# Attention loop rebuilt: values product a head behind in 64-query halves, projections moved by SP DMAs, the mask off TensorE

## The diff under test

- The values product of a step is made one step later, from one of two buffers of probabilities. Each block of 128 queries is split in two halves of 64, whose outputs lie on partitions 0 to 63 and 64 to 127; the moving operand has 66 columns where it had 96, and is read straight from the projected values.
- ScalarE and VectorE write the high and low parts of a projection as one 128-partition tile each (qk_hi, qk_lo), and six DMAs on SP's queue bring them to the four operands.
- The mask products are gone. VectorE adds the mask inside the reduction of the diagonal chunks, and GpSimd clears the upper triangle of the eight diagonal blocks of probabilities.
- Maxima are turned in two halves. The loop over heads is unrolled. After the last step the values product of the last head follows by itself.

```diff
+      def move_parts(n):
+          b = n % B
+          low, high = slice(0, DK), slice(DK, P)
+          sp.wait_ge(qk_hi_ready, 2 * n + 2)
+          if n >= B:
+              sp.wait_ge(scores_done, (n - B) * NS + NS)
+          sp.dma_start(query_hh[b][low, :].bitcast(F32), qk_hi[low, :].bitcast(F32)).then_inc(rows_moved[b], 16)
+          sp.dma_start(query_hh[b][high, :].bitcast(F32), qk_hi[low, :].bitcast(F32)).then_inc(rows_moved[b], 16)
+          sp.dma_start(key_hl[b][low, :].bitcast(F32), qk_hi[high, :].bitcast(F32)).then_inc(rows_moved[b], 16)
+          sp.dma_start(key_h1[b][low, :].bitcast(F32), qk_hi[high, :].bitcast(F32)).then_inc(scores_moved[b], 16)
+          sp.wait_ge(qk_lo_ready, 2 * n + 2)
+          sp.dma_start(key_hl[b][high, :].bitcast(F32), qk_lo[high, :].bitcast(F32)).then_inc(rows_moved[b], 16)
+          sp.dma_start(query_lm[b][low, :].bitcast(F32), qk_lo[low, :].bitcast(F32)).then_inc(scores_moved[b], 16)
...
+      def mask_probs(n, diagonal):
+          for c in diagonal:
+              block = p_t[n % 2][:, s_first[c]:s_first[c] + P]
+              pool.wait_ge(probs_ready, n * NS + c + 1)
+              pool.affine_select(block, block, pattern=[[1, P]], compare_op=ALU.is_ge, fill=no_share, base=0, channel_multiplier=-1).then_inc(probs_masked, 1)
...
+      def high_parts(n, c):
           cols = slice(HALF * c, HALF * (c + 1))
           act.wait_ge(qk_done, n * 2 + c + 1)
+          if n and c == 0:
+              act.wait_ge(rows_moved[(n - 1) % B], ((n - 1) // B + 1) * 64)
+              act.wait_ge(scores_moved[(n - 1) % B], ((n - 1) // B + 1) * 32)
+          act.activation(qk_hi[:, cols], pj[c][:], ACT.Identity, bias=b_heads[:, n // B:n // B + 1]).then_inc(qk_hi_ready, 1)
+      def exp_head(n):
           for c, (half, i, first, width) in enumerate(s_chunks):
+              if c == 0 and n >= 2:
+                  act.wait_ge(pv_done, n - 1)
               act.wait_ge(scores_done, n * NS + c + 1)
               before = max(FAST - width, 0)
+              act.activation(p_t[n % 2][:, s_first[c]:s_first[c] + width], st[c % 2][:, before:before + width], ACT.Exp, scale=DK ** -0.5).then_inc(probs_ready, 1)
+              if c < 2 and n + 2 < HEADS:
+                  high_parts(n + 2, c)
...
+      def low_parts(n, c):
+          cols = slice(HALF * c, HALF * (c + 1))
+          dve.wait_ge(qk_hi_ready, n * 2 + c + 1)
+          if n and c == 0:
+              dve.wait_ge(rows_moved[(n - 1) % B], ((n - 1) // B + 1) * 64)
+              dve.wait_ge(scores_moved[(n - 1) % B], ((n - 1) // B + 1) * 32)
+          dve.scalar_tensor_tensor(out=qk_lo[:, cols], in0=pj[c][:], scalar=b_heads[:, n // B:n // B + 1], in1=qk_hi[:, cols], op0=ALU.add, op1=ALU.subtract).then_inc(qk_lo_ready, 1)
...
+              if P * j >= HALF * c and P * j < HALF * c + width:
+                  if n or m:
+                      dve.wait_ge(rows_used, n * NM + m)
+                  dve.tensor_tensor_reduce(masked_rows[:, 0:width], sm[m % 2][:, 0:width], mask_w[:, HALF - width:], 1.0, -3.0e38, ALU.add, ALU.max, to).then_inc(rows_used, 1)
+              else:
+                  dve.tensor_reduce(to, sm[m % 2][:, 0:width], AX.X, ALU.max).then_inc(rows_used, 1)
...
+      def vector_step(n):
+          if n + 1 < HEADS:
+              maxima(n + 1, 0, 1)
+          if n >= 2:
+              divide(n - 2, 1)
+          if n + 1 < HEADS:
+              maxima(n + 1, 1, 2)
+          if n + 2 < HEADS:
+              low_parts(n + 2, 0)
+          if n + 1 < HEADS:
+              maxima(n + 1, 2, 3)
+          if n + 2 < HEADS:
+              low_parts(n + 2, 1)
+          if n + 1 < HEADS:
+              maxima(n + 1, 3, 6)
+              max_rows(n + 1, 0)
+              maxima(n + 1, 6, NM)
+          if n >= 1:
+              divide(n - 1, 0)
+          if n + 1 < HEADS:
+              max_rows(n + 1, 1)
...
+      def project(n, c):
+          if n:
+              pe.wait_ge(qk_lo_ready, n * 2 + c - 1)
+          if n >= 2 and c == 0:
+              pe.wait_ge(max_row_ready[0], n - 1)
+          if n >= 2 and n % B == 0 and c == 0:
+              pe.wait_ge(w_head_split, n + 2)
+          x = slice(n % B * L + HALF * c, n % B * L + HALF * (c + 1))
           product3(pj[c][:], (w_head_hi[:], w_head_lo[:]), (ln_hi[:, x], ln_lo[:, x])).then_inc(qk_done, 1)
+      def score_rows(n, m):
...
+              pe.wait_ge(rows_moved[b], (n // B + 1) * 64)
+          if m == 0 and n:
+              pe.wait_ge(max_row_ready[1], n)
+          if m == 1 and n or m >= 2:
               pe.wait_ge(rows_used, n * NM + m - 1)
           cols = max(width, FAST)
+          pe.matmul(sm[m % 2][:, 0:cols], query_hh[b][:, P * j:P * (j + 1)], key_hl[b][:, HALF * c:HALF * c + cols], start=True, stop=True).then_inc(rows_done, 1)
...
+      def scores(n, c):
+          b = n % B
           half, i, first, width = s_chunks[c]
           if c == 0:
+              pe.wait_ge(max_row_ready[0], n + 1)
+              pe.wait_ge(scores_moved[b], (n // B + 1) * 32)
+          if c == QT:
+              pe.wait_ge(max_row_ready[1], n + 1)
+          if n or c >= 2:
               pe.wait_ge(probs_ready, n * NS + c - 1)
           before = max(FAST - width, 0)
+          to = st[c % 2][:, 0:before + width]
           keys, queries = slice(P * i, P * (i + 1)), slice(first - before, first + width)
           pe.matmul(to, key_h1[b][:, keys], query_lm[b][:, queries], start=True, stop=False)
+          pe.matmul(to, key_hl[b][:, keys], query_hh[b][:, queries], start=False, stop=True).then_inc(scores_done, 1)
...
+      def weigh(n, first, end):
+          b, hd = n % B, n // B
+          pe.wait_ge(probs_masked, (n + 1) * TB)
+          if n and first == 0:
+              pe.wait_ge(o_ready, 2 * n)
+          for j in range(first, end):
+              half = j // QT
+              for i in range(j + 1):
+                  c = chunk_of[half, i]
+                  at = s_first[c] + P * j - s_chunks[c][2]
+                  for rows in (0, DK):
+                      mm = pe.matmul(pv[half][rows:rows + DK, VW * (j % QT):VW * (j % QT + 1)], p_t[n % 2][:, at + rows:at + rows + DK], v_all[:, b * TB + i, hd // 2, VW * (hd % 2):VW * (hd % 2 + 1)], start=(i == 0), stop=(i == j))
+          if end == TB:
+              mm.then_inc(pv_done, 1)
...
+      def tensor_step(n):
           def rows(m):
+              if n + 1 < HEADS:
+                  score_rows(n + 1, m)
+          def weighed(first, end):
+              if n:
+                  weigh(n - 1, first, end)
+          if n + 2 < HEADS:
+              project(n + 2, 0)
           rows(0)
+          if n + 2 < HEADS:
+              project(n + 2, 1)
+          scores(n, 0)
           rows(1)
+          scores(n, 1)
+          scores(n, 2)
+          rows(2)
+          scores(n, 3)
+          weighed(0, 5)
+          rows(3)
+          scores(n, 4)
+          rows(4)
+          scores(n, 5)
           rows(5)
+          scores(n, 6)
+          if n + 1 < HEADS:
+              turn_maxima(n + 1, 0)
+          scores(n, 7)
+          rows(6)
+          scores(n, 8)
+          rows(7)
+          scores(n, 9)
+          weighed(5, 7)
+          rows(8)
+          scores(n, 10)
+          rows(9)
+          scores(n, 11)
+          rows(10)
+          rows(11)
+          weighed(7, TB)
+          if n + 1 < HEADS:
+              turn_maxima(n + 1, 1)
...
+      for n in range(HEADS):
+          tensor_step(n)
+      weigh(HEADS - 1, 0, TB)
```

More of the change, by code:

```diff
@@ L25 @@
 SEL_K = VOCAB_AT + VOCAB
-VW = 96
-MAX_AT = 64
-MAX_END = MAX_AT + TB
+VW = 66
+MAX_AT = (64, 96)
+QT = 4
+HEADS = B * H
 NEG = -1.0e9
@@ L137, in tower @@
         arena_r = sb("arena_r", [P, 8 * L], F32R)
[L140 to L143, removed]
+        p_t = [part(4608 * i, s_first[NS]) for i in range(2)]
+        v_all = part(9216, NT, H // 2, 2 * VW)
+        mask_w = part(17664, HALF)
+        masked_rows = part(18176, HALF)
         query_hh = [arena_r[:, L * i:L * (i + 1)] for i in range(0, 2)]
@@ L149, in tower @@
         key_h1 = [arena_r[:, L * i:L * (i + 1)] for i in range(6, 8)]
[L151 to L167, removed]
+        o_t = [part(20480 + 512 * i, HALF) for i in range(2)]
+        tok_sel = part(0, B * L)
+        tok_tab = part(2048, D)
+        seen = part(2176, VOCAB, NFR, rows=slice(0, N_FFT))
+        re_sq = part(2720, VOCAB * NFR, rows=slice(0, N_FREQ))
+        im_sq = part(3264, VOCAB * NFR, rows=slice(0, N_FREQ))
+        mag = part(3808, VOCAB, NFR, rows=slice(0, N_FREQ))
+        proj_w = part(4352, VOCAB, D_STFT, rows=slice(0, N_FREQ))
+        proj_b = part(4992, D_STFT, rows=slice(0, NFR))
+        dft64 = part(5056, 2, N_FREQ, rows=slice(0, N_FFT))
+        w_v = part(8064, H * DK)
+        b_v = part(8576, 4, P)
+        ids_i = part(5824, B * L, rows=slice(VOCAB_AT, SEL_K)).bitcast(I32)
+        frames_i = part(7872, NFR, rows=slice(0, N_FFT)).bitcast(I32)
         vocab_row = sb("vocab_row", [N_FFT, VOCAB])
@@ L399, in _ @@
```

(226 more changed lines are left out.)

130 lines of the change are left out of this document (28 added, 102 removed).

## What the kernel has to compute

```python
qkv = x @ W_in + b_in                                  # 512 -> 8 heads x (q, k, v) x 64
attn = einsum('bihd,bjhd->bijh', q, k) * scale
attn = attn * mask - NEG * (1.0 - mask)                # causal
attn = softmax(attn, axis=2)
res = einsum('bijh,bjhd->bihd', attn, v).reshape(B, L, H * Dk)
return res @ W_out + b_out + x
```

## Baseline

| what | number |
|---|---|
| median of 3 runs | 720.51 us |
| span of the profiled execution | 719.5 us |
| TensorE busy, share of the span | 666.7 us, 93% |
| VectorE busy | 347.6 us, 48% |
| ScalarE busy | 298.4 us, 41% |
| GpSimd busy | 142.3 us, 20% |
| values product (L1190), share of the chain that ended last | 18% |
| a step of the attention, 202.97 to 221.18 us | TensorE 18.21 us busy, VectorE 11.94, ScalarE 9.80 |

### One profiled run, no edit

One profiled execution on the slowest core, in us unless ns is written; L12 is line 12 of the kernel. 1 busy time (PEld: TensorE's weight loads), 2 busy tenths in 40 slices (PEclk: granted clock), 3 DMA queues, 4 the chain that ended last, 5 costly groups with the idle time before them and its releaser, 6 DMA issues.

```text
span 719.5 us, 13139 instructions
## 1 busy us (share of the span) xinstructions
PE 666.7 (93%) x4615; PEld 578.9 (80%) x4615; DVE 347.6 (48%) x918; ACT 298.4 (41%) x528; POOL 142.3 (20%) x189
## 2 busy tenths in 40 slices
PE   3787999999999999999997899999985999999997
PEld 2665888888888888888885788988774889899997
DVE  3645666666666666664165822212248824222222
ACT  2372454545454545443333334444311544433331
POOL 9416111111111111130001711112102200112110
PEclk9897999999999999999999899999996899999999
DMA  5140222222222223220000001021000000110010
GB/s 188 38 88 5 46 48 44 47 44 47 44 47 44 47 44 86 60 44 15 1 1 1 1 30 30 29 58 30 30 30 1 0 1 1 30 59 29 29 45 29
DMA packets 24128, 26.86 MB, mean 37 GB/s; under 512 B 5321, under 2 KB 18385, under 8 KB 24050
## 3 DMA queue, kind: packets, MB, share of 16 engines
q0 software_dynamic: 3840, 12.59, 8.5%
q1 hardware_dynamic: 20260, 13.90, 6.5%
HBM read 12.84 MB, written 1.05 MB: 19 GB/s over the span
## 4 chain that ended last, share of the span: by engine, by line
PE 85%; DVE 9%; ACT 2%; issue 1%; POOL 1%; DMA 0%; SPq 0%; DVEq 0%; ACTq 0%; POOLq 0%
PE bank L1190 18%; PE bank L1326 17%; PE bank L1093 7%; PE bank L1095 6%; PE bank L1094 6%; PE bank L1150 6%; PE bank L1171 6%; PE bank L1172 5%; PE bank L1465 4%; PE bank L1174 1%; PE bank L1152 1%; DVE ln L790 1%; DVE stats L779 1%; PE bank L1275 1%; PE bank L1087 1%
## 5 line engine op out<-in xcount | busy, mean ns | idle before, releaser
L1326 PEld LDWEIGHTS bank<-w,arena 128*128 128x128 f32 (+1 forms) x1088 | 136.1, 187 | 18.2 <-DVE arena L970 4.8
L1326 PE MATMUL bank<-w,arena 128*128 128x128 f32 (+1 forms) x1088 | 145.6, 279 | 4.9 <-DVE arena L970 4.1
L666 ACT ACTIVATE arena<-bank 128x512 f32<-128x512 f32 x192 | 92.2, 490 | 128.7 <-PE bank L1174 88.3
L1190 PE MATMUL bank<-arena 128*128 128x96 f32 x1152 | 144.9, 276 | 0.4 <-ACT arena L666 0.4
L1190 PEld LDWEIGHTS bank<-arena 128*128 128x128 f32 x1152 | 140.6, 193 | 4.2 <-issue 0.5
L829 DVE TENSOR_REDUCE max_part<-bank 128x1 f32<-128x512 f32 (+3 forms) x128 | 73.6, 588 | 33.8 <-PE bank L1150 18.6
L715 ACT ACTIVATE arena<-bank,b 128x512 f32<-128x512 f32 (+2 forms) x96 | 51.6, 545 | 72.9 <-PE bank L1095 72.8
L1150 PE MATMUL bank<-arena_r 128*128 128x512 f32 (+1 forms) x192 | 77.0, 412 | 3.7 <-DVE max_part L829 3.0
L1171 PE MATMUL bank<-arena_r 128*128 128x512 f32 x192 | 78.4, 408 | 1.8 <-DVE arena_r L841 1.4
L970 DVE SCALAR_TENSOR_TENSOR arena<-bank,wsel_f,arena 128x128 f32<-128x128 f32 (+1 forms) x72 | 25.0, 349 | 89.0 <-PE bank L1326 88.6
L1172 PE MATMUL bank<-arena_r 128*128 128x512 f32 x192 | 67.1, 350 | 0.0
(11 more groups left out here) (202 smaller groups left out, 1116.5 us busy)
## 6 DMA issues: line engine op xcount, KB each, us to landing
arena_r<-k_high_up POOLq DMA_DIRECT2D x32, 256.0 KB, 4.0
arena_r<-arena_r POOLq DMA_DIRECT2D x16, 256.0 KB, 2.9
w<-in_w_f SPq DMA_DIRECT2D x16, 256.0 KB, 2.8
w<-in_w_g SPq DMA_DIRECT2D x16, 256.0 KB, 2.8
inverse<-in_inverse SPq DMA_DIRECT2D x1, 896.0 KB
fwd_pair<-in_fwd_pair SPq DMA_DIRECT2D x1, 768.0 KB
w_head<-in_w_qk SPq DMA_DIRECT2D x8, 64.0 KB, 1.7
hidden<-h SPq DMA_DIRECT2D x1, 512.0 KB, 3.2
```

What stands on the lines that cost most here:

```text
L666: act.activation(p_t[:, s_first[c]:s_first[c] + width], st[c % 2][:, before:before + width], ACT.Exp, scale=DK ** -0.5).then_inc(probs_rea ...
L1190: mm = pe.matmul(pv[half][:, VW * (j % 4):VW * (j % 4 + 1)], p_t[:, at:at + P], v_head[b][:, i, :], start=(i == 0), stop=(i == j))
L1326: mm = pe.matmul(bank[2 + k % RING[layer]][0:rows, 0:D], hid[:, c, P * t:P * t + rows], w2[i][:, c, :], start=(c == 0), stop=(c == FC - 1))
```

## A guess before measuring

TensorE was taken to bound the attention at 18.2 us a step; thirteen steps losing about 0.8 us give 10 us, the first step, last ones and drain give back some 5: 726 us, between 690 and 750.

## Measured

The edit cost 7.3% of the run time.

The kernel after takes 772.9 us (771.9 to 776.14, 4 runs) against 721.13 us of the kernel before: a ratio of 1.0732, with a 95% interval of 1.0702 to 1.0761. It is slower by 52 us, where 5 were forecast, and the time lies above the range. The profiled execution has a span of 772.0 us.

The account below looks back on a forecast made before the run.

Parts of the forecast that it names:

- the slower side: Whole kernel: the forecast's outcome that the change makes it slower, chance 0.52, against faster 0.40 and within 0.3% 0.08.
- The wait itself: Between last scores and next score rows: the fifth move lands some 8 us after issue, about 1.28 us each.
- The rival: Moves before the score rows: six overlap, fifth lands in 5 us; step 15.3 us, kernel about 675 us; faster 0.40.
- the work behind the wait: TensorE in each step after the wait for the moves: 10 to 10.5 us of work, making a step 18 to 18.5.
- the clock: TensorE after nearly 6 us idle in each step: its clock drops in some, costing half a microsecond to a microsecond.
- The removal: TensorE's step: values product from 7.9 to 4 us, mask products 2 us more; own work falls to about 12.2 us.
- the rest of the step: TensorE behind the last scores: two score rows, eight blocks of values and half a projection, some 2.2 us.

## Afterwards

### Why the prediction had the side right and the size wrong

The kernel after is 52 us slower, and the main cause is one that the forecast named: **the copies of a head's queries and keys are issued only when the last scores of the head two back have freed their buffers, and the next score rows, right behind, wait for them.** This is shown by the run that gave the operands of the score rows a third pair of buffers, so that their four copies go out in the middle of a step, ahead of the other two: 691.1 us instead of 772.9, with the rest of the change left in. The late copies cost 82 us, the half clock behind them included; all else in the change, taken together, saves 29 us against the kernel before (719.7 us on that chip). The forecast gave the slower side little more than an even chance (0.52) and came out 5 us above the kernel before, the small difference of two large terms, so the right side was partly luck.

- *The wait itself was sized right.* The forecast had the score rows' last copy, the fifth of the six, land 8 us behind the last scores, from 1.28 us a copy. It measured 8.26 us in the step read here and about 8.5 on average, since 4 of the 14 waits were 0.5 to 1 us longer. Putting the four needed copies first took 1.33 us off each of the 14 waits on average, and 19 us off the kernel. The rival, copies that overlap and land in 5 us, did not happen.
- *The step that failed is the work behind the wait.* What TensorE does in a step from the first score row to the last scores was forecast at 10 to 10.5 us and measured 13.86. Of the 3.4 to 3.9 us that were missing, 1.2 us are the clock, for which the forecast had put 0.5 to 1 us beside this term: with TensorE kept busy through the wait by idle products the kernel took 757.7 us, 15 us less. The other 2.2 to 2.7 us are there at full clock too: with the third pair of buffers the same stretch takes 12.68 us. The sum had counted products back to back. In the trace a pair of 64-row values products costs 0.063 us, not 0.055 (0.5 us over the 56 pairs of that stretch), and two of the scores wait for ScalarE, which writes the high parts in between: each starts 0.61 to 0.62 us after the 384-column product before it, where 0.18 us is the distance in a dense stretch, 0.9 us in all. What is left, about 1 us, is open; some of it lies at changes between kinds of product, as the first 512-column product behind a run of values takes 0.34 us from start to start, where the next takes 0.23.
- *The removal was worth less than forecast, for a reason that the sum did not hold.* TensorE's own work was put at 12.2 us a step, 6 less than before. With the third pair of buffers, and so without the late copies, the step is 16.68 us, 1.5 less than the 18.21 of before. Besides the 2.2 to 2.7 us above, the rest of the step, from the last scores to the next score row, takes 4.0 us where 2.2 were put: there the next score row is held up by a chain: the last maxima on VectorE, their transpose on TensorE, the division of the values and the row of maxima on VectorE, for which TensorE still waits 0.47 us. In the kernel after this chain was hidden under the wait for the copies.
- *The gap of 47 us* between 726 forecast and 772.9 measured is that: 13 steps at 22.6 us on average, between the first and the last of the 14 waits, where about 19 were put. Of the 3.6 us a step, about 0.5 lie in the wait and the rest in the work behind it.
- *The clock.* After 4.73 us without a product the granted clock was 0.50 (1.2 GHz) for the first 3 us of the next work, in step after step; with products in the wait it stayed at 1.00 (2.4 GHz). The Trainium skill, in "TensorE: Matmul & The Clock Gate", section "HAM oscillation — how this bites in real kernels", tells of a kernel that waits for a DMA at each tile and starts each tile at half clock; the trace here agrees, with 0.50 in the stretch behind the wait.

The old kernel had the same order without showing it. It copied behind the last scores too, but kept the second half of its queries' values product there, 52 of the 72 instructions and 5.7 us of TensorE's time. Its page shows next to no idle time ahead of the score rows (L1150), 3.7 us in the whole execution, 3.0 of them for maxima on VectorE:

```profile
L1150 PE MATMUL bank<-arena_r 128*128 128x512 f32 (+1 forms) x192 | 77.0, 412 | 3.7 <-DVE max_part L829 3.0
```

Moving the whole values product there again, now 4.4 us long, brought the new kernel to 733.6 us.

### What to carry to other kernels

Before a product is moved out of a place where it seems to be only work, ask which transfer it covers: here the 5.7 us of values behind the last scores covered the copies; 1.15 us of them stayed there, and the copies went from three to six. Follow each buffer from its last reader to its next writer; where a transfer starts at the last reader and its result is needed next, a third buffer for only the operands that are needed first can be worth more than the saving on the engine that waits, here 82 us against 29. When TensorE idles in each step, charge it twice: here 4.7 to 5.7 us for the wait and 1.2 us for the clock behind it.

### What the runs showed of the hardware that was not expected

- SP's issue of a 256 KB copy took 0.46 us for the first of a burst and 1.32 us for the fourth. The place in the burst alone does not set it: with the third pair of buffers the second copy took 1.39 us in the middle of a step, and the two behind it 0.62 and 0.60.
- The six copies between halves of 64 partitions moved 194 GB/s in the 8.00 us from their first issue, at a DMA share of 0.85, and 196 GB/s at the same share with 144 values instructions running beside them. With these the awaited copy still counted as landed 0.8 us later on average (9.2 against 8.4 us behind the first issue); why is open.
- The clock fell after shorter waits as well, but not after each: with the whole values product behind the last scores, the first 256-column product took 0.58 us after a wait of 3.17 us, and 0.39 us, its time at full clock, after one of 2.99 us; in all it was slow in 7 of 14 steps.
- The instructions of two 64-row f32 products side by side, with 66 columns, cost 0.061 us a pair in a run of 72 pairs (4.42 us for 144 instructions) and 0.063 in a run of 30.
